# Setup of a fused kernel: aggregation weights in four partition groups, hi copies on GpSimd, step 0's conv from three copies of x, orders anew

## The edit

- The eight expert weight matrices (4,096 columns and 64 of the bias) lay on 24 partitions, three copies of 8 rows. Now each quarter of the columns has a group of 32 partitions of its own (24 used), 1,088 columns wide, and `ats` is laid out four times, so that each aggregation matmul takes its quarter's 24 partitions. The sign of the middle rows now comes from a mask `low` with one value per partition. The load comes in two halves.
- GpSimd makes the hi copies of B, of x's first tile and of all the aggregation weights; before, ScalarE made the first two and half of the third.
- Step 0's conv ran on differences (`unit_p` with 12 matmuls and `unit_c` with 24, from `Xd`). Now it runs on x itself: `Xc` and `Xe` hold three copies of x, shifted by one, in hi and lo, and `unit_c0` has 12 matmuls for each of 4 groups, 48 in all; VectorE's subtractions `xd(0, .)` are gone. Later steps run as before.
- B's and T's lo parts and hi copies are made in parts; the differences of the dense weights (`t1` to `t4`) have buffers and waits of their own; the loads of Wc (`wcl`) come after `rx1`, behind the transfers of step 0, and the loads are ordered anew, among them step 0's x behind A, T, the bias and two of the dense pieces; the lists of all engines up to the loop are ordered anew. A small Gelu (`warm`) stands in ScalarE's list behind `zt(0)`.

The core of the diff (order of units of each engine, and the new functions):

```diff
+        Xc = (Xh, over("Xch1", "Wsh", [128, 3, 8, 64], 4 * BW, f32r))
+        Xe = (Xl, over("Xcl1", "Wsh", [128, 3, 8, 64], 5 * BW, f32r))
...
+        def parts(x, h):
+
+            r = x[:, 4 * h:4 * h + 4, :]
+            return bass.AP(r.tensor, r.offset, [r.ap[0], (1, 3), r.ap[1], (2, 64)])
...
             sp.dma_start(pack, mlp).then_inc(d_mlp, 16)
-            sp.dma_start(wkr[:, :], wkx).then_inc(d_wk, 16)
-            load_xT(0, 0)
-            load_xT(0, 1)
             sp.dma_start(Br[:, :, :], Bd).then_inc(d_b, 16)
+            wkload(0)
+            wkload(1)
+            load_xT0(0)
+            load_xT0(1)
             sp.dma_start(ccs, ccT).then_inc(d_cc, 16)
-            sp.dma_start(fsB[:, :], fsX).then_inc(d_fs, 16)
-            sp.dma_start(ebb[:, :], ebias.rearrange("(a n) -> a n", a=1).broadcast_to([128, E])).then_inc(d_eb, 16)
-            sp.dma_start(Ar[:, :, :], Ad).then_inc(d_a, 16)
+            load_xT(1, 1)
+            load_xT(1, 0)
             sp.dma_start(Tr[:, :, 0:2, :], Td).then_inc(d_t, 16)
             sp.dma_start(biasb[:, :], biasP.rearrange("(o n) -> o n", o=1).broadcast_to([128, L])).then_inc(d_bi, 16)
-            for k in range(2):
-                sp.dma_start(Wcr[:, 4 * k:4 * k + 4, :], Wcd[:, 4 * k:4 * k + 4, :]).then_inc(d_wc[k], 16)
-
-            w12()
+            gg(0)
+            gg(1)
             w22()
-            load_xT(1, 1)
-            load_xT(1, 0)
-            x0()
+            agb_out()
+            sp.dma_start(Ar[:, :, :], Ad).then_inc(d_a, 16)
+            w21()
+            sp.dma_start(fsB[:, :], fsX).then_inc(d_fs, 16)
+            load_x(0)
             load_x(1)
             load_agg1(0)
             load_agg1(1)
             load_agg1(2)
+            load_xT(2, 0)
             load_agg1(3)
             load_agb(1)
+            agg_out()
+            lora()
             rx0()
-            load_xT(2, 0)
-            rx(0, 1)
-            agg_out()
             load_x2(2)
+            load_xT(2, 1)
+            sp.dma_start(ebb[:, :], ebias.rearrange("(a n) -> a n", a=1).broadcast_to([128, E])).then_inc(d_eb, 16)
+            rx1()
+            wcl(0)
+            wcl(1)
...
-            pool.wait_ge(d_wk, 16)
-            pool.tensor_copy(wkh[:, wkc(0)], wkr[:, wkc(0)]).then_inc(g_wk, 1)
-            pool.tensor_copy(wkh[:, wkc(1)], wkr[:, wkc(1)]).then_inc(g_wk, 1)
...
+            for h in range(2):
+                pool.wait_ge(d_wk[h], 16)
+                pool.tensor_copy(wkh[:, 544 * h:544 * h + 544], wkr[:, 544 * h:544 * h + 544]).then_inc(g_wk, 1)
+            pool.wait_ge(d_b, 16)
+            pool.tensor_copy(Bh[:, :, :], Br[:, :, :]).then_inc(g_b, 1)
+            for h in range(2):
+                pool.wait_ge((d_z, d_z01)[h], 16)
+                pool.tensor_copy(xh(0, h)[:, :, :], xsrc(0, h)[:, :, :]).then_inc(g_txh, 1)
...
+            def xh0(q, h):
+                act.wait_ge(d_rx[q], 128)
+                if q == 0:
+                    act.wait_ge(p_cb, 1)
+                    act.wait_ge(d_abw, 16)
+                else:
+                    act.wait_ge(p_u, 4)
+                copy(Xc[q][:, :, 4 * h:4 * h + 4, :], parts(raw(0, q), h)).then_inc((a_x0, a_xs)[h], 1)
+
+            def cbp(g):
+                if g == 0:
+                    act.wait_ge(v_cb, 4)
+                if g < 2:
+                    act.wait_ge(v_x1, g + 1)
+                else:
+                    act.wait_ge(v_ty, g - 1)
+                copy(F[g % 2][:, :].rearrange("p (b n) -> p b n", b=4),
+                     cbX[:, g, 0:4].unsqueeze(2).broadcast_to([128, 4, 128])).then_inc(a_pc, 1)
...
+            act.activation(h1, H[:, 0:128], ACT.Gelu, bias=b0s).then_inc(a_mlp, 1)
             act.wait_ge(p_mlp, 2)
-            act.activation(h2, F[2][:, 128:256], ACT.Gelu, bias=b1s).then_inc(a_mlp, 1)
-            act.wait_ge(v_mlp, 2)
-            act.activation(atn, att, ACT.Exp, bias=nmx, accum_out=ssum).then_inc(a_mlp, 1)
-            act.wait_ge(d_wk, 16)
-            copy(wkh[:, wkc(2)], wkr[:, wkc(2)]).then_inc(a_wk, 1)
-            copy(wkh[:, wkc(3)], wkr[:, wkc(3)]).then_inc(a_wk, 1)
-            act.wait_ge(d_b, 16)
-            copy(Bh[:, :, :], Br[:, :, :]).then_inc(a_b, 1)
-            txh(0, 0)
-            txh(0, 1)
-
+            act.activation(h2, H[:, 128:256], ACT.Gelu, bias=b1s).then_inc(a_mlp, 1)
+            w11()
+            act.wait_ge(v_mlp, 1)
+            act.activation(atn, M[1][:, 384:392], ACT.Exp, bias=nmx, accum_out=ssum).then_inc(a_mlp, 1)
+            w12()
             evac(0)
             evac(2)
             evac(4)
             evac(5)
             evac(6)
             evac(7)
-            wc(0)
-            gg(0)
-            gg(1)
             gg(2)
             gg(3)
-            agb_out()
-            ah()
-            w11()
-            wc(1)
+            w(0)
+            txh(1, 0)
+            txh(1, 1)
             ut(0)
+            tuu(0)
             bias(0, 0)
             bias(0, 1)
-            tuu(0)
-            lora()
-            w21()
-            txh(1, 0)
-            vhi(0)
+            th()
+            th2()
             bias(0, 2)
             bias(0, 3)
-            th()
-            txh(1, 1)
-            lh()
+            ah()
+            vhi(0)
+            w(1)
+            ut(1)
+            w(2)
+            w(3)
+            tuu(1)
+            txh(2, 0)
             rx0()
             bias(1, 0)
-            ut(1)
-            w(0)
-            xsr0()
-            w(1)
+            vhi(1)
+            lh()
+            cbp(0)
+            cbp(1)
+            rx1()
             bias(1, 1)
-            tuu(1)
-            txh(2, 0)
-            xsd(0, 0)
-            pc(0, 0)
-            xsr(0, 1)
-            pc(0, 1)
-            w(2)
-            vhi(1)
+            xh0(0, 0)
+            xh0(0, 1)
+            txh(2, 1)
+            cbp(2)
+            xh0(1, 0)
+            xh0(1, 1)
...
+            def xl0(q, h):
+                if h == 0:
+                    dve.wait_ge(a_x0, q + 1)
+                else:
+                    dve.wait_ge(a_xs, q + 1)
+                if q == 1:
+                    dve.wait_ge(p_u, 4)
+                dve.tensor_tensor(Xe[q][:, :, 4 * h:4 * h + 4, :], parts(raw(0, q), h),
+                                  Xc[q][:, :, 4 * h:4 * h + 4, :].bitcast(fp32), ALU.subtract).then_inc((v_x0, v_xs)[h], 1)
...
+            def wkm(h):
+                dve.wait_ge(v_wk, 1)
+                dve.wait_ge(g_wk, h + 1)
+                n = slice(544 * h, 544 * h + 544)
+                dve.scalar_tensor_tensor(out=wks[:, n], in0=wkr[:, n], scalar=low[:, 0:1], in1=wkh[:, n].bitcast(fp32),
+                                         op0=ALU.mult, op1=ALU.add).then_inc(v_wk, 1)
...
+            wkm(0)
+            wkm(1)
+            dve.wait_ge(p_mlp, 4)
+            dve.tensor_copy(atsT[:, :], M[0][:, 0:128]).then_inc(v_mlp, 1)
+            txl(0, 0)
             evac(1)
             evac(3)
-            blo()
-            txl(0, 0)
+            blo(0)
+            txl(0, 1)
             agb_small()
+            blo(1)
+            t1()
+            w(0)
+            tsum()
+            txl(1, 0)
+            txl(1, 1)
+            csb()
             agb_first()
-            tsum()
-            txl(0, 1)
-            wc(0)
+            vv(0)
+            t2()
+            tlo()
+            tlo2()
+            alo()
+            vlo(0)
+            t3()
+            t4()
+            addx(0, 0)
+            addx(0, 1)
+            w(1)
+            vv(1)
             cb(0)
             cb(1)
-            alo()
-            t3()
-            csb()
-            wc(1)
-            vv(0)
             cb(2)
-            txl(1, 0)
-            vlo(0)
-            t1()
-            addx(0, 0)
-            txl(1, 1)
-            addx(0, 1)
-            llo()
-            t2()
+            cb(3)
+            txl(2, 0)
             addx(0, 2)
             addx(0, 3)
-            cb(3)
-            tlo()
-            t4()
-            xd(0, 0)
-            xlr(0)
-            w(0)
-            xld(0)
-            vv(1)
-            xd(0, 1)
-            xlr(1)
-            ty(0, 0)
-            ty(0, 1)
+            llo()
             vlo(1)
-            txl(2, 0)
-            lA(0)
+            w(2)
+            w(3)
+            xl0(0, 0)
+            xl0(0, 1)
             addx(1, 0)
             addx(1, 1)
-            xld(1)
-            w(1)
+            ty(0, 0)
+            txl(2, 1)
+            ty(0, 1)
+            xl0(1, 0)
+            xl0(1, 1)
+            lA(0)
             ty(0, 2)
+            wc(0)
             ty(0, 3)
-            w(2)
+            wc(1)
...
+            def unit_c0(g):
+                q, h = g // 2, g % 2
+                pe.wait_ge(a_pc, g + 1)
+                pe.wait_ge((v_x0, v_xs)[h], q + 1)
+                if g == 0:
+                    pe.wait_ge(v_t, 2)
```

(193 more changed lines are left out.)

336 lines of the change are left out of this document (146 added, 190 removed).

## What the kernel has to compute

```python
# cond conv, K = 8 kernels mixed per batch element (128 elements, 64 channels, length 1024)
h = gelu(cond @ W0 + b0); h = gelu(h @ W1 + b1)
att = softmax(h @ W2 + b2)                                   # 128 x 8
agg_w = einsum('bk,koi->boi', att, weight[..., 0]); agg_b = att @ bias_k
c0 = einsum('boi,bih->boh', agg_w, x) + agg_b[:, :, None]
x = x + einsum('bsd,od->bso', c0, A @ B.T) + ffn_bias        # low rank, RANK = 128
# grouped conv of 9 taps, 4 groups, plus a conditional and a side bias
c1 = conv(x, weight1, pad=4, groups=4) + cond @ c_weight.T + fside
# dense 1024 x 1024 and, per token, the LoRA (rank 8) of the expert with the largest gate
x = x + c1 @ W_up.T + lora_B[top1] @ (lora_A[top1] @ c1)
```

## Where the time went without the edit

| | |
|---|---|
| median of 3 runs | 1109.08 us (1108.52 to 1109.31) |
| span of the profiled execution | 1106.9 us |
| PE busy (matmul) | 1080.5 us, 98% |
| PEld busy (weight load) | 1049.8 us, 95% |
| DVE busy | 912.0 us, 82% |
| ACT busy | 605.8 us, 55% |
| POOL busy | 4.6 us |
| DMA moved | 152.03 MB, mean 137 GB/s |

### One profiled run, no edit

How to read it: one execution, slowest core, us unless ns; L and a number is a source line. 1 busy time by engine, 2 the same in 40 slices (tenths; PEclk the granted TensorE clock), 3 DMA queues, 4 the chain that set the end, 5 groups by cost and what they waited for, 6 DMA issues and landing times.

```text
span 1106.9 us, 19141 instructions
## 1 busy us (share of the span) xinstructions
PE 1080.5 (98%) x7020; PEld 1049.8 (95%) x7020; DVE 912.0 (82%) x1670; ACT 605.8 (55%) x1243; POOL 4.6 (0%) x17
## 2 busy tenths in 40 slices
PE   6699999999999999999999999999999999999998
PEld 4589999999999999999999999999999999999998
DVE  6999888878888888887887887887887887888774
ACT  5765555655565555565554565554565555555441
POOL 1000000000000000000000000000000000000000
PEclk9799999999999999999999999999999999999999
DMA  9755444455444545445455444546444545543421
GB/s 342 221 133 151 136 113 122 148 155 143 136 115 112 147 152 150 134 115 121 136 150 158 128 112 123 139 145 160 130 117 114 142 142 161 133 125 92 107 58 77
DMA packets 118481, 152.03 MB, mean 137 GB/s; under 512 B 21885, under 2 KB 92285, under 8 KB 118237
## 3 DMA queue, kind: packets, MB, share of 16 engines
q1 hardware_dynamic: 116660, 148.36, 48.7%
q10 hardware_dynamic: 1728, 2.46, 0.7%
HBM read 80.87 MB, written 35.95 MB: 106 GB/s over the span
## 4 chain that ended last, share of the span: by engine, by line
PE 91%; DVE 4%; DMA 1%; ACT 1%; issue 1%; SPq 1%; ACTq 0%; DVEq 0%
PE M L1445 40%; PE H L1445 9%; PE G L1445 9%; PE F L1394 8%; PE F L1344 8%; PE F L1315 3%; PE F L1316 2%; PE F L1314 2%; PE M L1379 2%; PE G L1379 2%; PE M L1480 2%; SPq L355 1%; DMA Xr<-x 1%; PE F L1331 1%; PE F L1332 1%
## 5 line engine op out<-in xcount | busy, mean ns | idle before, releaser
L1445 PE MATMUL M<-Wsh,yh 128*128 128x384 f32 x896 | 308.3, 344 | 0.8 <-DVE yl L976 0.8
L1445 PE MATMUL M<-Wsl,yh 128*128 128x384 f32 x896 | 302.6, 338 | 0.0
L1445 PE MATMUL M<-Wsh,yl 128*128 128x384 f32 x896 | 302.3, 337 | 0.0
L925 DVE STREAM_TRANSPOSE yr<-F 128x512 f32<-128x512 f32 x126 | 90.2, 716 | 110.7 <-PE F L1394 110.7
L1445 PEld LDWEIGHTS M<-Wsh,yh 128*128 128x128 f32 x896 | 168.5, 188 | 4.4 <-DVE yl L976 1.1
L1445 PEld LDWEIGHTS M<-Wsl,yh 128*128 128x128 f32 x896 | 168.8, 188 | 2.7
L1445 PEld LDWEIGHTS M<-Wsh,yl 128*128 128x128 f32 x896 | 168.2, 188 | 0.0
L453 ACT ACTIVATE yh<-yr 128x1024 fp32r<-128x1024 f32 (+1 forms) x127 | 120.3, 948 | 20.1 <-DVE yr L940 14.9
L554 ACT ACTIVATE F<-G,cbX 128x128 f32<-128x128 f32 x252 | 70.4, 342 | 81.7 <-PE G L1379 81.7
L554 ACT ACTIVATE F<-M,cbX 128x128 f32<-128x128 f32 x260 | 72.6, 342 | 63.4 <-PE M L1379 63.4
L453 ACT ACTIVATE F<-biasb 128x512 f32<-128x512 f32 x124 | 74.5, 601 | 43.4 <-DVE yr L925 42.7
(11 more groups left out here) (199 smaller groups left out, 2529.9 us busy)
## 6 DMA issues: line engine op xcount, KB each, us to landing
x<-in_xP_dram SPq DMA_DIRECT2D x64, 516.0 KB, 4.2
xTr<-in_xT_dram SPq DMA_DIRECT2D x64, 512.0 KB, 3.8
Xr<-x SPq DMA_DIRECT2D x506, 64.5 KB, 2.5
out_dram<-x SPq DMA_DIRECT2D x62, 516.0 KB, 3.4
agb<-agb_scratch SPq DMA_DIRECT2D x31, 128.0 KB, 3.4
agg<-agg_scratch SPq DMA_DIRECT2D x60, 32.0 KB, 3.3
Wsr<-in_Wsd_dram SPq DMA_DIRECT2D x2, 768.0 KB, 11.4
Wsr<-in_Wsd_dram ACTq DMA_DIRECT2D x2, 768.0 KB, 7.5
```

What stands on the lines that cost most here:

```text
L925: dve.transpose(dst.rearrange("p j k m -> p (j k) m").rearrange("p (k r) (g b n) -> p g b k r n", r=2, g=2, b=4)[:, g % 2], F[g % 2][:, :] ...
L1445: last = pe.matmul(dst, w[:, y, k, :], m, start=fresh and n_ == 0, stop=k == 3 and n_ == 2, skip_group_check=True)
```

## On the chip

New time over old: 0.9954, so close to no change.

The changed kernel takes 1104.2 us (median; 1102.83 to 1104.35), against 1108.89 us before (four runs of each): 4.7 us less, a ratio of 0.9954 with a 95% interval of 0.994 to 0.9968. The profiled execution has a span of 1102.6 us against 1106.9. TensorE's matmul time fell from 1080.5 to 1077.8 us, VectorE's busy time from 912.0 to 907.0 us; GpSimd's rose from 4.6 to 8.6 us.

The account below looks back on a forecast made before the run. The prediction took TensorE to bound the running kernel and VectorE the setup; 2.5 + 5 us gained, less 1.5 to 2.9 paid, made about 5.5 us less: 1103.5 us, range 1098 to 1109.

Parts of the forecast that it names:

- the 2.5 us for an earlier conv: Step 0's conv in the setup: it was to start only about 2.5 us sooner, as VectorE still had work in a row.
- the 1.5 to 2.9 us for twelve more matmuls: Step 0's conv on TensorE: 48 matmuls and not 36 were to cost 1.5 to 2.9 us.
- TensorE is the bound behind the setup, VectorE in it: Whole kernel: TensorE busy 1002.68 of 1006.90 us after 100 us; VectorE, busy 88.84 of the first 100 us, paces the setup.
- About 5 us of later TensorE work done early: Setup on TensorE: products of steps 1 and 2 fill waits, about 5 us of later work done before the conv starts.
- VectorE's mask operations on the aggregation weights fall to 1.4 us, and GpSimd's hi copies hold nobody up: Early setup: weight subtraction falls from 1.17 + 4.01 to 1.4 us, aggregation ends some 3.5 us sooner; GpSimd's copies, about 1 us each, aren't late.
- TensorE's idle time in the first 100 us falls from 22 to 15 us: First 100 us on TensorE: idle time was to fall from 22 to about 15 us.
- The way to slower: Step 0's y blocks, behind weight splits on VectorE, come some 8 us late: 1112 us; slower by over 0.2% had chance 0.12.

## Afterwards

### Why the total was right and four of its steps were not

The forecast was 1103.5 us (1098 to 1109), made of 5.5 us gained; 4.7 us were measured, 1104.2 us. Direction and size hold. That the size is so near is in part luck: the 2.5 us for an earlier conv didn't come, most of the 1.5 to 2.9 us for twelve more matmuls wasn't paid either, and the two misses nearly cancel. The sum also has neither the later first row nor the waits that went from behind it, both told below.

The main cause of the gain: about 4.9 us of TensorE's work (both halves of step 2's `unit_u` and its `unit_tu`, and the second half of step 0's conv) is done while TensorE must wait for VectorE anyway, ahead of the first `row` of the dense product and not behind it. By the timelines, some 3 us of waits behind the first row are gone besides: up to 100 us TensorE is idle for 0.07 us from there on, against 2.1 us before. Both together outweigh that the first row starts 4.2 us later, at 58.47 us against 54.26. Two measurements carry this: with only 14 of these matmuls (one half of `unit_u`, and `unit_tu`, about 1.7 us) back behind the first rows the time rose by 2.7 us, to 1106.87 us (6.3 us, to 1110.47, as long as ScalarE's list wasn't matched to it); and with VectorE's removed work put back the first row moved by 3.05 us and the time by 3.6 us, to 1107.77 us. So it takes both: VectorE's list sets when the first row starts, and what TensorE has behind it sets the end. The 3 us of waits have no run of their own.

Point by point:

- **TensorE is the bound behind the setup, VectorE in it: right.** Behind 100 us TensorE idles 4.2 us before and 4.1 us after. In the setup, 4.8 us of work put back on VectorE made the first row 3.05 us later.
- **About 5 us of later TensorE work done early: right in size,** 4.9 us by the timelines. The forecast had all of it ahead of the conv's start; of these 4.9 us only 1.40 us, the first half of step 2's `unit_u`, stands there, the rest between the conv's start and the first row.
- **VectorE's mask operations on the aggregation weights fall to 1.4 us, and GpSimd's hi copies hold nobody up: wrong.** The two operations took 2.68 us, because GpSimd's copies ran beside them; with the copies of B and x back on ScalarE they took 1.47 us. VectorE also waited 0.74 us for GpSimd's copy of x. The forecast counted GpSimd's time and not what it does to VectorE. The last aggregation matmul was through at 13.5 us against 15.6, so 2.1 and not 3.5 us sooner. It cost little in the end: with the copies back on ScalarE the kernel took 1103.69 us, not to be told from 1104.2, since VectorE then waited longer for two loads (1.70 and 2.63 us against 0.15 and 1.94). What the four partition groups are worth alone wasn't tried.
- **The conv starts 2.5 us sooner: wrong.** Its first matmul came at 48.18 us. Before, the conv started at 44.44 us with `unit_p(0, 0)` and at 47.97 us with `unit_c(0, 0)`, so by neither mark is it sooner. The forecast names VectorE's work as what holds the conv up, and not SP's queue: the LoRA load now waits until the first half of the matrices is written to DRAM, lands at 41.1 us, and ScalarE and VectorE stood 1.97 and 1.94 us before its split. With that split put later in both engines' lists, the conv started at 44.52 us and the kernel took 1101.44 us, 2.8 us less. This is what the changed kernel left unused.
- **The twelve matmuls more cost 1.5 to 2.9 us: wrong, too high.** Most of them run where nobody waits for them: VectorE waited for the conv once, 1.04 us for its first group, in which three of the twelve stand, so the price is about 0.6 us, an estimate. The conv on x itself is a gain as a whole: with the conv back on differences and 36 matmuls, the kernel took 1110.79 us, 6.6 us more. The first row came 5.0 us later in that run, with 2.7 us of subtractions back on VectorE and a 2.9 us wait for ScalarE, and the rows behind it started at a granted clock of 0.53 (1.00 in the changed kernel), which makes up the other 1.7 us. That is for this order of the lists.
- **TensorE's idle time in the first 100 us falls from 22 to 15 us: wrong as a measure.** It fell to 20.8 us. The work done ahead fills waits in one place and the first row comes later in another; the sum of idle up to a fixed time doesn't show work that has been pulled ahead, the time of a fixed piece of work does.
- **The way to slower (VectorE delivers step 0's blocks late behind the weight splits):** it is half true, the first row does come 4.2 us later, with the splits of two dense weight pieces ahead of it, and it starts 0.11 us behind the lo part of Wc, which is ready 1.9 us later than that of `y`. It didn't make the kernel slower, for TensorE had work to fill part of that time. That the splits were then done and out of the way is a likely reason for the fewer waits behind the first row; no run tested it.

### What to carry to other kernels

Where one engine feeds another through a setup, price a reordering by a fixed piece of work behind it: when it starts, what has been done by then, and what still waits behind it. Work that the bound engine does early, in a wait, is worth about its full time; more matmuls cost only where another engine stands waiting for them; and a lone instruction whose DMA is late stops its whole list, so move a split whose result is needed late behind the work that waits for nothing. Before giving copies to GpSimd look at what VectorE does beside them.

### What the runs showed of the hardware

**VectorE and GpSimd slow each other.** GpSimd's timeline of the changed kernel:

```profile
8.27 0.64 POOL L478 CAST wkh<-wkr 128x544 fp32r<-128x544 f32 x1 [1.42 <-DMA wkr<-in_wkx_dram]
8.85 1.53 POOL L480 CAST Bh<-Br 128x1024 fp32r<-128x1024 f32 x1
10.33 2.51 POOL L483 CAST xTh<-xTr 128x1024 fp32r<-128x1024 f32 x2
```

VectorE's two mask operations, both operands in SBUF, took 1.20 and 1.55 us, against 0.78 us each with GpSimd's copies of B and x gone, and the lo part of x's first tile, from 11.89 us on, took 2.03 us and not 1.23. GpSimd's copy of B and its first of x took 1.53 us each, its second of x, which started just ahead of VectorE's lo part, 1.04 us. The second mask operation ended at 10.96 us, 0.58 us behind the end of GpSimd's copy of B, and that lo part at 13.92 us, 1.08 us behind the end of GpSimd's second copy of x: as if most of each had only then begun. The Trainium skill's page "SBUF — State Buffer", section "Who interferes with whom", says that a VectorE instruction with two SBUF inputs contends with a GpSimd instruction that reads SBUF, over a pair of ports that it calls an exclusive lock. The trace agrees, by the 0.58 and 1.08 us.

**Matmuls on different groups of 32 partitions overlap.** The aggregation on TensorE's timeline, changed kernel:

```profile
11.30 0.79 PE L1547 MATMUL M<-wks,atsT 24*128 24x512 f32 x2 [2.35 <-DVE atsT L1217]
11.32 0.79 PE L1547 MATMUL H<-wks,atsT 24*128 24x512 f32 x1
11.32 0.79 PE L1547 MATMUL F<-wks,atsT 24*128 24x512 f32 x1
```

Four start within 0.02 us of each other and end together. Their outputs fit the first matmul of each partition group, though the list has the two of a group next to each other: the one into `H`, fifth in the list, starts at 11.32 us, and the one into `G`, the fourth, at 11.90 us. Seven of the eight are through by 12.6 us. The Trainium skill's page "TensorEngine Tiling (Array Packing)", section "Key Properties", says that different tiles can load weights and multiply in parallel; the trace agrees, by these starts.
